# Twenty unread products of 512 columns while the first expert stage is prepared, and fifty in place of thirty ahead of the last norm

## The edit

The helper moves to the end of the attention stage and takes the bank as an argument. Sixteen products into bank 6 stand behind the projection's products, behind two waits for the fp16 weights that they read; four more follow the transposes of the first expert stage. Ahead of the last norm's transposes there are fifty in place of thirty.

```diff
@@ -1796,10 +1796,19 @@
             mm.then_inc(s["proj_ps"], 1)
+        def keep_busy(n, to):
+
+            for _ in range(n):
+                nc.tensor.matmul(bank[to][:], w16["d_w1"][0][:, 0:HID], w16["d_wd"][0][:, 0:512], start=True, stop=True)
+
+        pe.wait_ge(s["w_high"], len(SPLITS))
+        pe.wait_ge(s["w_stacked"], len(STACKED))
+        keep_busy(16, 6)
         pe.wait_ge(s["proj_taken"], NG)
 
         pe.wait_ge(s["w_in_b"], w_count["b"])
         turn_pe(pe, 1)
+        keep_busy(4, 6)
 
         def routes():
@@ -1950,13 +1959,8 @@
         pe.wait_ge(s["w_taken"], NG)
 
-        def keep_busy(n):
-
-            for _ in range(n):
-                nc.tensor.matmul(bank[7][:], w16["d_w1"][0][:, 0:HID], w16["d_wd"][0][:, 0:512], start=True, stop=True)
-
         pe.wait_ge(s["w_in_d"], w_count["d"])
-        keep_busy(30)
+        keep_busy(50, 7)
         turn_pe(pe, 3)
```

## What the kernel has to compute

```python
h = h + L0_attn(layernorm(h))      # 8 heads, windows of 64, relative bias
h = h + L0_ffn(layernorm(h))       # 8 experts of 64->128->64, the best 2 weighted
h = h + L1_attn(layernorm(h))      # rmsnorm, linear attention over 65 + 4 keys
h = h + L1_ffn(layernorm(h))       # 64->256 gelu, softmax gate, the best of 8 experts
...
def L1_ffn(x):
    H = gelu(x @ W1 + b1)                          # erf form
    probs = softmax(H @ Wg + bg); assign = argmax(probs)
    out = sum_e where(assign == e, probs[:, e] * (H @ Wd[e] + bd[e]), 0)
```

## Baseline

| what | before |
|---|---|
| time, median of 3 (lowest to highest) | 1012.05 us (1011.61 to 1012.65) |
| the profiled execution: time; span of its slowest core | 1014.24 us; 1012.4 us |
| spans of the 8 cores | 997.4 to 1012.4 us |
| mean granted TensorE clock of the slowest core | 0.878 |
| TensorE busy, share of the span | 85% |
| granted clock, 800 to 870 us / 870 to 880 / 880 to 890 / 890 to 900 | 0.50 / 0.60 / 0.83 / 1.00 |
| granted clock, 960 to 970 us / 970 to 980 / 980 to 990 / 990 to 1000 | 0.50 / 0.84 / 0.50 / 0.80 |

### Its profile

The page is one execution under the profiler, slowest core; times in us unless marked ns, Lnnn a source line. Parts: engine busy times, 40 slices in busy tenths (PEclk is TensorE's granted clock), DMA queues, the critical chain, the costliest instruction groups (busy, mean ns, idle before and its releaser), DMA issues.

```text
span 1012.4 us, 31035 instructions; the slowest of 8 cores (997.4 to 1012.4 us)
## 1 busy us (share of the span) xinstructions
PE 865.2 (85%) x12983; PEld 579.1 (57%) x12983; DVE 605.6 (60%) x1132; ACT 592.9 (59%) x1058; POOL 529.5 (52%) x764
## 2 busy tenths in 40 slices
PE   5657888999898999898999998999889598767888
PEld 2225666778677877677877783333212155545745
DVE  4656666766677766567756664444422486586357
ACT  1446757766676677577757675656768153561221
POOL 5798477855579654789555544455520252250020
PEclk9999899999999999899989998999979555685568
DMA  5668999887998699899886854544442200000000
GB/s 111 161 150 156 196 174 168 167 152 175 190 186 158 134 192 179 179 166 163 154 161 145 158 129 124 131 110 118 123 117 59 61 2 0 2 1 1 1 0 11
DMA packets 215193, 120.57 MB, mean 119 GB/s; under 512 B 182461, under 2 KB 183789, under 8 KB 215055
## 3 DMA queue, kind: packets, MB, share of 16 engines
q1 hardware_dynamic: 215055, 118.59, 57.9%
HBM read 61.52 MB, written 10.89 MB: 72 GB/s over the span
## 4 chain that ended last, share of the span: by engine, by line
PE 54%; DVE 11%; SPq 10%; POOL 7%; ACT 6%; DMA 6%; issue 6%; DVEq 0%; ACTq 0%; POOLq 0%
PE bank L202 28%; SPq L398 4%; PE bank L623 4%; PE bank L522 4%; SPq L374 3%; PE bank L604 3%; DMA rows<-hidden 3%; PE bank L661 2%; POOL hidden L1368 2%; DMA rstd_dram<-rstd 2%; SPq L348 2%; ACT rows L900 1%; PE bank L648 1%; PE bank L1719 1%; PE bank L1753 1%
## 5 line engine op out<-in xcount | busy, mean ns | idle before, releaser
L1368 POOL TENSOR_TENSOR hidden<-dev,hidden 128x512 f16<-128x512 f32 x160 | 196.2, 1230 | 134.0 <-ACT hidden L847 131.9
L1057 DVE TENSOR_SCALAR dev<-bank,bias 128x512 f32<-128x512 f32 x160 | 119.6, 748 | 121.1 <-PE bank L202 111.0
L1065 DVE TENSOR_TENSOR dev<-dev,scale 128x512 f32<-128x512 f32 x160 | 136.1, 861 | 84.0 <-DMA scale<-rstd_dram 83.8
L830 ACT ACTIVATE squares<-dev 128x512 f32<-128x512 f32 x144 | 90.4, 627 | 68.2 <-DVE dev L1057 66.5
L841 ACT ACTIVATE dev<-dev,shift,gain 128x512 f32<-128x512 f32 x136 | 109.8, 807 | 11.8 <-DVE dev L1065 11.2
L202 PE MATMUL bank<-inv_y,half_inv 104*128 104x256 f16 x768 | 112.6, 285 | 2.1 <-issue 2.1
L202 PEld LDWEIGHTS bank<-inv_y,half_inv 104*128 104x128 f16 x768 | 96.4, 146 | 30.2 <-issue 5.8
L202 PE MATMUL bank<-fwd_y,rows 128*128 128x52 f16 x1536 | 101.4, 225 | 13.1 <-DMA rows<-hidden 12.9
L202 PE MATMUL bank<-hidden,conv_w 128*128 128x512 f16 x384 | 112.1, 403 | 0.0
L202 PEld LDWEIGHTS bank<-fwd_y,rows 128*128 128x128 f16 x1536 | 98.8, 167 | 19.8 <-DMA rows<-hidden 12.6
L900 ACT ACTIVATE rows<-bank,fc_b 128x512 f32<-128x512 f32 x128 | 81.4, 699 | 22.0 <-PE bank L648 21.7
(11 more groups left out here) (280 smaller groups left out, 1548.3 us busy)
## 6 DMA issues: line engine op xcount, KB each, us to landing
scale<-rstd_dram SPq DMA_DIRECT2D x160, 256.0 KB
mix_w<-in_mix_w SPq DMA_DIRECT2D x16, 624.0 KB, 6.1
mix_w<-hidden SPq DMA_DIRECT2D x132, 64.0 KB, 2.0
rstd_dram<-rstd SPq DMA_DIRECT2D x40, 128.0 KB
spec_dram<-stage SPq DMA_DIRECT2D x32, 156.0 KB, 3.3
mixed<-spec_dram SPq DMA_DIRECT2D x16, 312.0 KB, 4.5
variants<-hidden SPq DMA_DIRECT2D x60, 64.0 KB, 2.0
rows<-hidden SPq DMA_TRANSPOSE x128
```

The lines of the kernel that those rows point to most:

```text
L830: act.activation(squares[:, (t % SQ) * CHUNK:(t % SQ + 1) * CHUNK], dev_chunk(g, t), ACT.Square).then_inc(s["square_ready"], 1)
L1057: dve.tensor_scalar(dev_chunk(g, t), conv_bank(g, t)[:], 1 / W_SCALE, bias[:, P:P + 1], ALU.mult, ALU.add).then_inc(s["dev_ready"], 1)
L1065: dve.tensor_tensor(d, d, scale[n % SCALES][:], ALU.mult).then_inc(s["normed"], 1)
L1368: pool.tensor_tensor(state[:, QCOLS + t * CHUNK:QCOLS + (t + 1) * CHUNK], dev_chunk(g, t), state[:, t * CHUNK:(t + 1) * CHUNK], ALU.subtra ...
```

## Measured

The kernel needs nearly the same time, 0.39% less.

| | before | after |
|---|---|---|
| time, median of 20 runs (lowest to highest) | 1011.88 us (1007.13 to 1032.74) | 1008.10 us (1004.28 to 1012.78) |
| ratio, with its 95% interval | | 0.9961 (0.9946 to 0.9977) |
| the profiled execution: time; span of its slowest core | 1014.24; 1012.4 us | 1004.28; 1002.2 us |
| mean granted TensorE clock of the slowest core | 0.878 | 0.885 |

The change is faster by 0.39%, some 3.9 us. The slowest core was core 4 before and is core 5 after, and of the 10.2 us between the two profiled spans 5.8 lie ahead of the first expert transposes (864.43 and 858.64), nearly all in the tower, which the change doesn't touch. So the difference is better read in the parts of the tail, on all eight cores of each profiled execution.

What follows compares the result with a forecast made beforehand. One chain of small steps across TensorE, VectorE and ScalarE, mostly at TensorE's lower clock level, was taken as the bound where the change acts; 1012.05 - 3.0 - 1.5 = 1007.5 us, range 1004.5 to 1011.5.

Steps and rivals of the forecast that it cites:

- The term of 3.0 us: First expert stage: clock high by about 863, not 878; 3.0 of ScalarE's 4.1 us of waits taken as gained.
- ScalarE's two waits: ScalarE waited 1.90 and 2.22 us for first-layer products at the first expert stage; 3.0 of these 4.1 us expected gained.
- The branch: First expert stage: clock up in time but falling among the routing products; 1 us there, nothing at the last norm, 1011.
- the main line: High clock gives 3.0 us at the first expert stage and 1.5 us at the last norm: 1007.5 us.
- the first site: First expert stage: sixteen products fit in TensorE's 6.81 us standstill during the norm, four behind the transposes; 3.0 us gained.
- both prices: First expert stage: 3.0 us gained, or only 1 us should the clock fall among the routing products.
- the fork: First expert stage: whether the clock, once up, falls among the routing products (1 us) or not (3.0 us).
- the second site: Last norm: twenty more products there give 2.2 us, less 0.7 us for running too long: 1.5 us.
- The step that gave the four later products no work to do: First expert stage: four more products fit behind the transposes, while the first chunk goes through VectorE and ScalarE.
- a wrong reading: Last norm: 13 us of mostly TensorE work behind it ran at 0.50; all at the high level would return about 3.8 us.
- the 2.2 us taken: Last norm: 2.2 of about 3.8 us, as ScalarE's activations bound it and small gate products may let the clock fall halfway.
- The overhang: Last norm: twenty more products take some 4.2 us of a 3.56 us gap, 0.7 us too long.

Runs made afterwards that it cites:

- the first site alone: Kernel after with thirty products ahead of the last norm in place of fifty, sixteen and four kept at the first expert stage: 1008.84 us, ratio 0.9978.

## Afterwards

### Why the prediction was right, and which steps of it were not

The change made the kernel faster by 0.39% (1011.88 to 1008.10 us, ratio 0.9961, interval 0.9946 to 0.9977); forecast were 1007.5 us, out of 3.0 us gained at the first expert stage and 1.5 us at the last norm. In the parts of the trace it was 2.8 and 1.1 us.

**The main cause is TensorE's granted clock at the entry of the first expert stage.** Before, it stood at 0.50 (1.2 GHz) until 13 to 14 us behind the stage's first transposes. Sixteen wide products, issued while VectorE does the norm, raise it to 1.00 (2.4 GHz) 3 to 5 us ahead of them, and with four more behind the transposes it stays up for another 6 to 7 us. The stage falls from 50.84 to 48.05 us as a mean of the cores, 2.8 of the 3.9 us. Put in alone, this part of the change gave 1008.84 us and a stage of 47.69 us. With the same twenty products of 8 columns in place of 512 the clock stayed at 0.50 and the kernel took what it took before (ratio 1.0000, 0.9976 to 1.0024; stage 50.35 us). The term of 3.0 us was close: over the four kernels that had no wide products there and the two that had sixteen and four the stage took 50.50 and 47.87 us, a gain of 2.63.

**Where the 2.8 us lie.** The prediction looked for them in ScalarE's two waits of 1.90 and 2.22 us and in twenty routing products at half their 3.63 us. The trace puts 2.5 us between the transposes and the end of the routing products (9.09 to 6.60 us). Of the two waits the first fell to 0.41 us or less on every core. The second stayed at 2.22 us on four cores, the slowest among them, and fell to between 1.53 and 1.90 us on the other four; so the two waits held less of the gain than was taken from them.

**The branch came true beside the main line.** The prediction had a branch in which the clock is up in time but falls among the routing products; it gave the first site 1 us then and the second nothing, 1011 us in all. In the kernel after it did fall there on four of eight cores, and with the first site alone on one. Three of those five cores took 49.4 us for the stage, 1.1 us under the 50.50 of the kernels without wide products, and two took 48.0 and 48.1, 2.4 us under it. The other eleven cores, where the fall came at the end of the routing products or behind them, took 47.13 to 47.90 us, 2.6 to 3.4 under it. So both prices were met, the 1 us on three cores and the 3.0 on eleven, and what failed was to take the fork as one or the other for the whole chip: the 2.8 us are a mean over both kinds. Over the eight cores of the kernel after, the later the clock rose, the later it fell (read in windows of 1 us). On core 5 it rose 4.6 us ahead of the transposes and fell 5.8 behind them, on core 7 it rose 3.2 ahead and fell 7.0 behind. The slowest core (core 5) was of the poorer kind, and the second site paid in part all the same.

**The step that gave the four later products no work to do.** The prediction only said that they fit. They are what the first site hangs on. Without them the clock rose in time but fell again within four microseconds of the transposes' start on seven of eight cores, the routing products took 3.63 us again, and the stage took 50.45 us; the ratio was 1.0005 (0.9974 to 1.0037). With all twenty ahead of the transposes the stage took 49.68 us: two cores kept the clock, six didn't (ratio 1.0002, 0.9973 to 1.0031). TensorE pauses 1.70 us behind the transposes when nothing is put there; four products fill some of it and cost nothing, since the chain runs through VectorE and ScalarE meanwhile: the first product of the first layer starts 2.75 us behind the transposes' start with the four and without them.

**The last norm: near by luck, out of a wrong reading.** The prediction took 13 us of TensorE work at 0.50 behind the last transposes from the slowest core. That core was the exception, as the last 24 gate products show, on core 4 and on core 0 (TensorE's timeline of the kernel before):

```profile
986.63 4.21 PE L1967 MATMUL bank<-w_d,area 128*104 128x8 f32 x24
```

```profile
979.12 2.72 PE L1967 MATMUL bank<-w_d,area 128*104 128x8 f32 x24
```

Seven of the eight cores came from the transposes to the end of the gate products in 10.0 us, since their clock rose again 5 to 6 us behind the transposes' start, and core 4 alone needed 13.04. There was less to gain than the 2.2 us taken, in this pair of executions: 32.65 to 31.22 us, or 1.4. The overhang was 0.35 us as a mean and not 0.7. Net that is 1.07 us for 1.5. Over all executions with thirty products (five kernels, 40 cores) and fifty (two kernels, 16 cores) the wait and the part behind together took 45.69 and 44.22 us, a gain of 1.47; eleven of the 40 cores with thirty needed the 13 us. Which cores do so varies from execution to execution: with thirty products the part behind ran from 31.51 to 33.78 us as a mean of eight cores, with fifty it took 31.22 and 30.49. Fifty alone measured 0.9987 (0.9962 to 1.0011), which by time alone is not told from nothing; that the second site pays rests on these parts of the trace.

**Fewer products at the last norm did worse, and why is only in part shown.** Forty-four products ended ahead of the norm's results and delayed nothing, but on four of eight cores the clock then fell 6 us behind the transposes' start in place of 9, and the part behind took 33.3 us where it took 30.6. By time it is told neither from thirty nor from fifty alone (ratio 1.0000, 0.9971 to 1.0029). With fifty, fourteen of sixteen cores took 30.4 to 30.7 us, and those are the fourteen that the products delayed, by some 0.2 to 0.6 us. The two that they didn't delay took 31.95 and 34.87 us, both in the execution of the kernel after. But four cores with forty-four held the clock without any delay, so the overhang goes with a clock that holds and isn't shown to be its cause.

That one program gives two kinds of cores agrees with the Trainium skill, "TensorE: Matmul & The Clock Gate", section "Part 1: The HAM clock gate (the "warmup" mystery)": it says of the clock's rise that its point isn't tied to the kernel's start and so depends on where the first products happen to fall. The runs here show as much for the fall: the same twenty products ahead of the transposes kept the clock on two cores and lost it on six.

What stays open: why the clock falls among the routing products on some cores even with the four, and whether wide products between them would hold it. It wasn't tried. Nor was any run made with the four alone.

### What to carry to other kernels

Where a stage begins with a norm on another engine and TensorE's clock is down, wide unread products in its idle time can raise it for the stage, if they end before the norm does; then look at the next pause of TensorE behind them, as four products there decided over nearly the whole gain. Judge such a change by the parts of the trace on all cores: the slowest core's row showed 13.0 us where seven others had 10.0, and a gain of 0.1% can't be read off the time. At the last norm fifty products, with up to 0.6 us of delay, took less than forty-four with none (wait and part behind together 44.2 against 44.9 us); with one execution of the latter that is a hint and not a rule.

### What the runs showed of the hardware

TensorE can be busy by the records with the clock at 0.50: in the window from 981 to 983 us of the kernel with forty-four products, core 0, it was busy for 2.00 of 2.00 us with fourteen small products at 0.50:

```profile
core 0: us, PE busy (x) PEld busy (x) DVE busy (x) ACT busy (x) POOL busy (x), PEclk, DMA share, GB/s
...
981.00:983.00 2.00, 2.00 (x14) 2.00 (x13) 0.00 (x0) 1.20 (x1) 0.56 (x2) 0.50 0.03 8
```

And the clock fell with only short pauses of TensorE before it: in the kernel with all twenty products ahead it fell on core 7 at about 864 us, with no pause longer than 1.70 us since the products' end. But in the 3.49 us from that end (859.78) to the first product of the first layer (863.27) TensorE did only the ten transposes, 1.05 us (TensorE's timeline; the product at 863.80 is the last that isn't at the low clock throughout):

```profile
863.27 0.34 PE L1829 MATMUL bank<-tok_x,w_b_w 128*128 128x416 f16 x1 [1.70 <-DVE tok_x L2193]
...
863.80 0.48 PE L1830 MATMUL bank<-tok_x,w_b_w 128*128 128x416 f16 x1
864.48 0.53 PE L1829 MATMUL bank<-tok_x,w_b_w 128*128 128x416 f16 x1 [0.20 <-ACT hid L2067]
```

A busy share of 100% doesn't tell that the clock is high; the granted clock has to be read beside it.
